# A two-level quantised Flamingo block: the last token tile, the first up group and the first down tile reworked

## Chip, cores and metric

The kernel runs on one core of one Trainium2 chip. The metric is the device time of one execution in microseconds; the time before is the median of three runs.

## What is computed

The input x is 2 batches of 2048 tokens with 512 features, 4096 tokens in all. A gated cross attention is added to it, and then a gated feed-forward network whose operands are rounded to 8-bit steps. The scale of each activation tensor is its largest absolute value over the *whole* tensor, so the network can't begin before the last token has left the attention, and the down projection can't begin before the last product of gate and up.

```python
def _act_fake_quant(x, clip_factor):
    scale = jax.nn.sigmoid(clip_factor) * jnp.max(jnp.abs(x)) / QMAX
    return jnp.clip(_ste_round(x / scale), -QMAX - 1.0, QMAX) * scale
...
xq = _act_fake_quant(x, clip_x[0])
gate = jnp.einsum('bsh,ih->bsi', xq, _weight_fake_quant(w_gate))
up = jnp.einsum('bsh,ih->bsi', xq, _weight_fake_quant(w_up))
h = _act_fake_quant(jax.nn.silu(gate) * up, clip_down[0])
return jnp.einsum('bsi,hi->bsh', h, _weight_fake_quant(w_down))
...
x = x + jnp.tanh(g_xattn[0]) * _L0_xattn_ref(_layernorm(x, axis=-1), ctx_768, mask_BxS2_bf1, ...)
x = x + jnp.tanh(g_ffn[0]) * _L0_ffn_ref(_layernorm(x, axis=-1), ...)
```

## The kernel before

The tokens are 32 tiles of 128 (NT = 32, one token per partition); x stays in SBUF as x1. There are three blocks of code, and all engines meet between them.

**Attention** goes over the tiles in slots: slot n does the scores of tile n, the outputs of tile n-1, the output projection of tile n-2 and the end of tile n-3, each engine in an order of its own written out in its `slot`. At the end of a tile DVE adds the projection to x1 (L562) and takes its statistics (bn_stats L573, bn_aggr L585); POOL makes reciprocal deviation and bias of them, rs2 and nb2 (`deviation2`, L357 to L362); ACT takes the absolute value of the normalised row (L424) and DVE its maximum, into xmax (L609). For the last tile nothing is left to run beside this. The projection of a tile is 12 matmuls of 512 columns (`project`, with `three` at L721 to L723: a product of two values that are each split into a high and a low part). The last tile's goes to the bank of the queries, p_q.

**Up** first makes one scale of the 32 columns of xmax: DVE reduces them (L1065), TensorE adds a diagonal matrix up over the partitions (L1185), DVE reduces again and works out sx, rsq, nbq and sgu (L1071 to L1078). TensorE runs matmuls meanwhile whose result nobody reads (`keep_warm`, L1178). Then the first group of four token tiles is made ready: ACT quantises to int8 (`quantise`, L1021), DVE casts to bf16 (L1135), TensorE transposes (`tile_transpose`, L1147), DVE copies the transposed tile from PSUM to xqT (`place`, L1129). Later groups go another way (POOL casts, L1015; a DMA transposes) while the group before is multiplied. Each of 8 groups has 11 steps of 8 matmuls with 512 columns (L1161), an activation (L1046), a product and its maximum (L1118, L1122). In the first two groups DVE, ACT and TensorE also quantise and transpose the down weights (L1103, L1032, L1171). Four of the eight groups of products are spilled to HBM.

**Down** makes one scale of the products in the same manner (L1266 to L1278) and then goes over 32 tiles: DVE quantises 128x1408 values to int8 (`quantise`, L1283), ACT casts them to bf16 (L1259) and asks for a spilled tile (L1261), TensorE multiplies in 11 matmuls of 512 columns (L1332), DVE scales out of PSUM (`scale_out`, L1289), POOL adds x1 (L1244), SP sends the tile out (L1235). Four output buffers go round, and TensorE has four banks. For the very last tile DVE adds instead of POOL (L1307). DVE's order in the loop is: quantise tile v+2, then scale out tile v.

## Time and profile before

| what | us |
|---|---|
| median of 3 runs (667.67 to 668.32) | 667.89 |
| the profiled execution's own time | 665.65 |
| its span in the profile | 663.9 |
| TensorE busy in the span | 634.2 (96%) |
| DVE busy | 507.3 (76%) |
| ACT busy | 331.9 (50%) |
| POOL busy | 166.5 (25%) |

The profiled execution is one more run, 2.24 us below the median, and what lies outside its span is 1.75 us. Matmuls overlap in the pipeline, and their ends are modelled, so the time of one matmul in a stream is read from the distance of two starts and not from its duration. The same holds for DVE and ACT where one instruction follows another without a wait: the next starts up to 0.1 us before the end shown. The attention ends at 412 us, up at 579 us.

### The profile page before, as it was taken

Reading aid. Unit: us, or ns where it says so; the run is one execution under the profiler, and the core shown is the slowest. Engines: PE = TensorE matmul, PEld = TensorE weight load, DVE = VectorE, ACT = ScalarE, POOL = GpSimd, SP = SyncE. Lnnn points to the kernel's source line nnn. Section 1 sums busy time; section 2 is a strip of 40 time slices with the busy share of each in tenths; the row PEclk is TensorE's granted clock in tenths of the full one; section 3 lists DMA queues with packets and bytes.
Section 4 is the critical chain, followed back from the end, with each engine's and each line's share of the span. In section 5 each row is a group of like instructions: output and inputs, shape, how many; then the busy total and the mean of one; then the engine's idle time right before and its main releaser. Section 6 shows DMA issues by size and latency. Waiting matters only on the chain. (4 is left out here: it accounts for less than half of the span.)

```text
span 663.9 us, 12956 instructions
## 1 busy us (share of the span) xinstructions
PE 634.2 (96%) x4035; PEld 479.8 (72%) x4035; DVE 507.3 (76%) x947; ACT 331.9 (50%) x511; POOL 166.5 (25%) x374
## 2 busy tenths in 40 slices
PE   6888999999999999999999997999999999899997
PEld 6578999999999999999999995444444444344443
DVE  4687878878787878877776755799888888866664
ACT  1455454545444554544443442677555554355553
POOL 5122231323232232211110111110111110047775
PEclk9999999999999999999999998999999999999999
DMA  6259311101102010100000001434765110089623
GB/s 224 95 160 305 94 48 25 48 24 40 31 25 47 24 47 24 33 1 1 1 2 1 1 1 41 150 142 81 207 207 197 24 32 17 0 308 395 273 110 117
DMA packets 49687, 59.83 MB, mean 90 GB/s; under 512 B 32084, under 2 KB 32238, under 8 KB 49646
## 3 DMA queue, kind: packets, MB, share of 16 engines
q1 hardware_dynamic: 43854, 42.52, 21.4%
q10 hardware_dynamic: 5792, 16.80, 7.1%
q8 instruction: 22, 0.36, 0.2%
q14 instruction: 19, 0.16, 0.1%
HBM read 32.50 MB, written 19.92 MB: 79 GB/s over the span
## 5 line engine op out<-in xcount | busy, mean ns | idle before, releaser
L523 DVE TENSOR_REDUCE sb_smax<-ps_s 128x8 f32<-128x616 f32 x64 | 51.1, 798 | 64.1 <-PE ps_s L760 63.9
L1161 PE MATMUL ps_g<-sb_xqT,sb_wgu 128*128 128x512 bf16 x352 | 90.3, 379 | 0.6 <-DVE sb_xqT L1129 0.5
L1161 PE MATMUL ps_u<-sb_xqT,sb_wgu 128*128 128x512 bf16 x352 | 90.3, 379 | 0.0
L1046 ACT ACTIVATE sb_silu<-ps_g,sb_sgu 128x512 f32<-128x512 f32 x88 | 60.5, 687 | 59.1 <-PE ps_g L1161 31.9
L429 ACT COPY sb_pT<-ps_p 128x512 f32<-128x512 f32 (+1 forms) x96 | 46.4, 521 | 70.1 <-PE ps_p L771 70.1
L721 PE MATMUL ps_q<-sb_xT_hi,sb_wq_hi 128*128 128x256 f32 x256 | 77.6, 303 | 2.0 <-DVE sb_q_lo L514 1.5
L782 PE MATMUL ps_o<-sb_vblk,sb_pT 128*128 (+4 forms) x640 | 79.0, 270 | 0.1
L1332 PE MATMUL ps_z<-sb_wdT,sb_hq 128*128 128x512 bf16 x352 | 76.1, 379 | 1.2 <-ACT sb_hq L1259 1.2
L782 PEld LDWEIGHTS ps_o<-sb_vblk,sb_pT 128*128 128x128 f32 (+1 forms) x640 | 76.8, 191 | 0.6 <-ACT sb_pT L429 0.3
L1118 DVE SCALAR_TENSOR_TENSOR sb_h<-ps_u,sb_sgu,sb_silu 128x512 f32<-128x512 f32 (+1 forms) x88 | 65.9, 749 | 14.8 <-PE ps_u L1161 13.7
L723 PE MATMUL ps_q<-sb_xT_hi,sb_wq_lo 128*128 128x256 f32 x256 | 72.3, 282 | 0.0
L722 PE MATMUL ps_q<-sb_xT_lo,sb_wq_hi 128*128 128x256 f32 x256 | 72.2, 282 | 0.0
L1244 POOL TENSOR_TENSOR sb_wgu<-sb_wgu,sb_x 128x512 f32<-128x512 f32 x31 | 53.8, 1737 | 52.9 <-DVE sb_wgu L1289 52.9
L1122 DVE TENSOR_REDUCE sb_hmax<-sb_h 128x1 f32<-128x512 f32 (+1 forms) x88 | 60.4, 686 | 7.6
L1332 PEld LDWEIGHTS ps_z<-sb_wdT,sb_hq 128*128 128x128 bf16 x352 | 34.4, 98 | 43.0 <-ACT sb_hq L1259 1.7
L1161 PEld LDWEIGHTS ps_u<-sb_xqT,sb_wgu 128*128 128x128 bf16 x352 | 34.4, 98 | 41.5 <-DVE sb_h L1118 0.5
L417 ACT CAST sb_oT_hi<-ps_x 128x512 fp32r<-128x512 f32 x31 | 18.2, 587 | 88.8 <-PE ps_x L805 88.8
L1161 PEld LDWEIGHTS ps_g<-sb_xqT,sb_wgu 128*128 128x128 bf16 x352 | 33.8, 98 | 39.4 <-DVE sb_xqT L1129 0.7
L1259 ACT CAST sb_hq<-sb_h 128x1408 bf16<-128x1408 int8 x32 | 43.6, 1365 | 34.8 <-DVE sb_h L1283 34.8
L529 DVE TENSOR_TENSOR sb_prob<-ps_s,sb_smax 128x616 f32<-128x616 f32 x64 | 51.0, 797 | 3.0
L721 PE MATMUL ps_y<-sb_wo_hi,sb_oT_hi 128*128 128x512 f32 x124 | 51.3, 414 | 1.1 <-DVE sb_wo_lo L605 1.1
L357 POOL TENSOR_TENSOR sb_ve<-sb_mvt,sb_eps 128x1 f32<-128x1 f32 x32 | 6.1, 190 | 180.3 <-DVE sb_mvt L585 180.3
(156 smaller groups left out, 1350.3 us busy)
## 6 DMA issues: line engine op xcount, KB each, us to landing
h_spill<-sb_h SPq DMA_DIRECT2D x4, 2816.0 KB, 9.5
sb_h<-h_spill ACTq DMA_DIRECT2D x16, 704.0 KB, 6.2
out_dram<-sb_wgu SPq DMA_DIRECT2D x32, 256.0 KB, 2.0
sb_x<-in_x_dram ACTq DMA_DIRECT2D x1, 4096.0 KB, 17.8
sb_w_in<-in_L_ffn_w_gate_dram SPq DMA_DIRECT2D x11, 256.0 KB, 2.7
sb_w_in<-in_L_ffn_w_up_dram SPq DMA_DIRECT2D x11, 256.0 KB, 2.6
sb_h<-in_L_ffn_w_down_dram SPq DMA_DIRECT2D x4, 704.0 KB, 5.9
sb_x<-in_x_dram SPq DMA_DIRECT2D x2, 1024.0 KB, 12.2
```

The costliest lines, as they stand in the source:

```text
L523: dve.tensor_reduce(smax[:, half, :].rearrange("p (g h) -> p g h", g=2), half_scores(), X, ALU.max).then_inc(v_max, 1)
L529: dve.tensor_tensor(prob[t % 2][:, half, :].rearrange("p (g h m) -> p g h m", g=2, h=HG), half_scores(), smax[:, half, :].rearrange("p (g ...
L721: pe.matmul(o, hi, rhi, start=first, stop=False)
L722: pe.matmul(o, hi, rlo, start=False, stop=False)
L723: return pe.matmul(o, lo, rhi, start=False, stop=last)
L782: last = pe.matmul(p_o[:, first:end + 1, :].rearrange("p h d -> p (h d)"), pT[rows, half * KB + j, :], vblk[rows, span(b), half, SLOT0[j]: ...
L1046: act.activation(silu[(j * KI + i) % 2][:, :, :].rearrange("p t n -> p (t n)"), p_g[(j * KI + i) % 2][:, :], ACT.Silu, scale=sgu[:, i:i + ...
L1118: dve.scalar_tensor_tensor(steps_h, p_u[(j * KI + i) % 2][:, :, :], sgu[:, KI + i:KI + i + 1], silu[(j * KI + i) % 2][:, :, :], ALU.mult, ...
L1122: dve.tensor_reduce(hmax[:, span(u)], steps_h, mybir.AxisListType.XY, ALU.max, apply_absolute_value=True).then_inc(v_hmax, 1)
L1161: last = pe.matmul(banks[(j * KI + i) % 2][:, :], wgu[:, what, k, i * P:(i + 1) * P], xqT[j][:, k, :], start=(k == 0), stop=(k == KD - 1))
L1244: pool.tensor_tensor(yd[k], yd[k], x1[:, span((v + RT) % NT), :].rearrange("p a d -> p (a d)"), ALU.add).then_inc(g_out, 1)
L1332: last = pe.matmul(p_z[k % 4][:, :], hq[k % 4][:, i, :], wdT[:, i, :], start=(i == 0), stop=(i == KI - 1))
```

## The change

It touches four places. (1) The last token tile is projected and finished by halves of 256 columns, the first in p_q, the second in the upper half of p_y, and DVE has a function of its own for it, `last_row`; slots 34 and 35 of DVE are replaced by it. ACT no longer takes the absolute value of this tile: DVE takes maximum and minimum of the row before it is normalised, normalises those four values, and takes the largest absolute value of them. (2) The first group's four tiles are quantised by ACT (tiles 0 and 2) and DVE (1 and 3), cast by POOL (0 and 2) and DVE (1 and 3), transposed in the order 1, 0, 3, 2 into four banks, and copied by ACT (1 and 3) and DVE (0 and 2). The four more buffers and two more banks are those of the down weights. (3) The first tile of each round of 16 in the down block is quantised, cast and multiplied in pieces of 512, 512 and 384 of its 1408 values, and DVE makes the second tile's quantisation ahead of the scale row dscale. (4) The last tile of each round is multiplied in two halves of 256 columns (22 matmuls in place of 11), scaled in two, and the very last one is added and sent out in two. SP's loop over the output transfers is written out.

```diff
-                            if c == 2 and runs(n - 4, NT):
+                            if c == 2 and runs(n - 4, NT - 1):
...
+                    def last_row():
+                        m = NT - 1
+                        for half, cols in enumerate(HALVES):
+                            part = x1[:, m, cols]
+                            dve.wait_ge(t_y, m + 1 + half)
+                            dve.tensor_tensor(part, y_half[half], part, ALU.add).then_inc(v_x1, 1)
+                            dve.wait_ge(v_x1, m + 1 + half)
+                            if half == 0:
+                                dve.wait_ge(v_st2, m)
+                            dve.bn_stats(bn2[:, half, :], part).then_inc(v_bn2, 1)
+                            if half == 0:
+                                for i, op in enumerate((ALU.max, ALU.min)):
+                                    dve.tensor_reduce(ends[:, half, i:i + 1], part, X, op).then_inc(v_ends, 1)
+                        dve.wait_ge(v_bn2, m + 2)
+                        dve.wait_ge(g_nb2, m)
+                        dve.bn_aggr(mvt[:, :], bn2[:, :, :]).then_inc(v_st2, 1)
+                        dve.wait_ge(a_abs, m)
+                        dve.tensor_reduce(xmax[:, m - 1:m], xabs[:, :], X, ALU.max).then_inc(v_xmax, 1)
+                        for i, op in enumerate((ALU.max, ALU.min)):
+                            dve.tensor_reduce(ends[:, 1, i:i + 1], x1[:, m, HALVES[1]], X, op).then_inc(v_ends, 1)
+                        dve.wait_ge(v_ends, 4)
+                        dve.wait_ge(g_nb2, m + 1)
+                        dve.tensor_scalar(ends_n[:, :, :], ends[:, :, :], rs2[:, m:m + 1], nb2[:, m:m + 1],
+                                          ALU.mult, ALU.add).then_inc(v_ends, 1)
+                        dve.wait_ge(v_ends, 5)
+                        dve.tensor_reduce(xmax[:, m:m + 1], ends_n[:, :, :], mybir.AxisListType.XY, ALU.max,
+                                          apply_absolute_value=True).then_inc(v_xmax, 1)
...
+                        if last_tile(m):
+                            for half, cols in enumerate(HALVES):
+                                if half:
+                                    pe.wait_ge(v_x1, m)
+                                for k in range(KD):
+                                    last = three(y_half[half], o_hi[:, k, :], o_lo[:, k, :],
+                                                 wo_hi[:, k, cols], wo_lo[:, k, cols], k == 0, k == KD - 1)
+                                last.then_inc(t_y, 1)
+                            return
...
+                    for i, n in enumerate((0, 2)):
+                        pool.wait_ge(a_xq8, i + 1)
+                        pool.tensor_copy(first_qb[n][:, :], first_q8[n][:, :]).then_inc(c_xqb, 1)
...
-                    for n in range(TG):
-                        quantise(n, n)
+                    for n in (0, 2):
+                        act.activation(first_q8[n][:, :], x1[:, n, :], ACT.Identity, bias=nbq[:, n:n + 1],
+                                       scale=rsq[:, n:n + 1]).then_inc(a_xq8, 1)
+                    for i in (0, 2):
+                        n = FIRST[i]
+                        act.wait_ge(t_t, i + 1)
+                        act.copy(xqT[0][:, :, n * P:(n + 1) * P], first_t[n][:, 0:KD, :]).then_inc(a_xqT, 1)
...
+                    dve.wait_ge(v_sx, 4)
+                    for i, n in enumerate((1, 3)):
+                        dve.tensor_scalar(first_q8[n][:, :], x1[:, n, :], rsq[:, n:n + 1], nbq[:, n:n + 1],
+                                          ALU.mult, ALU.add).then_inc(v_xq8, 1)
+                        dve.wait_ge(v_xq8, i + 1)
+                        dve.tensor_copy(first_qb[n][:, :], first_q8[n][:, :]).then_inc(v_xqb, 1)
                     dve.tensor_scalar(sgu[:, :], swgu[:, :], sx[:, :], None, ALU.mult).then_inc(v_sx, 1)
+                    for i in (1, 3):
+                        n = FIRST[i]
+                        dve.wait_ge(t_t, i + 1)
+                        dve.tensor_copy(xqT[0][:, :, n * P:(n + 1) * P], first_t[n][:, 0:KD, :]).then_inc(v_xqT, 1)
...
-                    def tile_transpose(n, t):
-                        wait(pe, c_xqb, n + 1)
-                        wait(pe, c_xqT, n - 1)
+                    def tile_transpose(n):
+                        pe.wait_ge(v_xqb if n % 2 else c_xqb, n // 2 + 1)
...
+                PIECES = [slice(0, 4), slice(4, 8), slice(8, KI)]
+                HALVES = [slice(0, D // 2), slice(D // 2, D)]
+                z_half = [p_z[(RT - 1) % 4][:, HALVES[0]], p_d[:, :, :].rearrange("p k n -> p (k n)")[:, HALVES[1]]]
...
+                        if v % RT == 0:
+                            for i, piece in enumerate(PIECES[:-1]):
+                                act.wait_ge(v_piece, v // RT * 2 + i + 1)
+                                act.copy(hq[0][:, piece, :], h8[0][:, piece, :]).then_inc(a_piece, 1)
...
+                        for half, cols in enumerate(HALVES):
+                            y = yd[k % NY][:, cols]
+                            if half == 0:
+                                dve.wait_ge(t_half, v // RT + 1)
+                            else:
+                                dve.wait_ge(t_z, v + 1)
+                            dve.tensor_tensor(y, z_half[half], dscale[:, cols], ALU.mult)\
+                               .then_inc(v_yd if half else v_half, 1)
+                            if v == 2 * RT - 1:
+                                if half:
+                                    dve.wait_ge(v_yd, KD + 2 * RT)
+                                else:
+                                    dve.wait_ge(v_half, 2)
+                                dve.wait_ge(g_out, 2 * RT - 1 + half)
+                                dve.tensor_tensor(y, y, x1[:, RT - 1, cols], ALU.add).then_inc(g_out, 1)
...
                     quantise(0, 0)
+                    quantise(1, 1)
                     dve.wait_ge(t_d, 1)
...
+                            if k == RT - 1:
+                                for half, cols in enumerate(HALVES):
+                                    for i in range(KI):
+                                        last = pe.matmul(z_half[half], hq[k % 4][:, i, :], wdT[:, i, cols],
+                                                         start=(i == 0), stop=(i == KI - 1))
+                                    last.then_inc(t_z if half else t_half, 1)
+                                continue
```

## Rows read from the trace of the kernel before

**Rows 1.** The chain that ended last, in order of time: start us, us, what.

```profile
583.58 76.16 PE ps_z L1332 x352
...
659.77 0.70 DVE sb_wgu L1289
...
660.49 0.69 DVE sb_wgu L1307
```

**Rows 2.** Groups by line: count, busy us, mean ns of one, idle before.

```profile
L1161 PE MATMUL ps_g<-sb_xqT,sb_wgu 128*128 128x512 bf16 x352 | 90.3, 379 | 0.6 <-DVE sb_xqT L1129 0.5
...
L1332 PEld LDWEIGHTS ps_z<-sb_wdT,sb_hq 128*128 128x128 bf16 x352 | 34.4, 98 | 43.0 <-ACT sb_hq L1259 1.7
```

**Rows 3.** Timeline, end of the attention: start us, us, engine, line, [idle before <-releaser].

```profile
405.98 0.65 DVE L609 TENSOR_REDUCE sb_xmax<-sb_xabs 128x1 f32<-128x512 f32 x1
...
407.19 0.69 DVE L562 TENSOR_TENSOR sb_x<-ps_q,sb_x 128x512 f32<-128x512 f32 x1 [0.56 <-PE ps_q L723]
...
408.64 0.18 DVE L585 BATCH_NORM_AGGREGATE sb_mvt<-sb_bn 128x2 f32<-128x6 f32 x1
...
410.16 0.81 ACT L424 ACTIVATE sb_xabs<-sb_x,sb_nb,sb_rs 128x512 f32<-128x512 f32 x1 [1.95 <-POOL sb_nb L362]
411.01 0.69 DVE L609 TENSOR_REDUCE sb_xmax<-sb_xabs 128x1 f32<-128x512 f32 x1 [1.61 <-ACT sb_xabs L424]
```

**Rows 4.** Timeline, queries of one tile, 256 columns: second and twelfth matmul of 12.

```profile
300.51 0.28 PE L722 MATMUL ps_q<-sb_xT_lo,sb_wq_hi 128*128 128x256 f32 x1
...
301.71 0.28 PE L723 MATMUL ps_q<-sb_xT_hi,sb_wq_lo 128*128 128x256 f32 x1
```

**Rows 5.** Groups by line: a DVE instruction over 256 columns, mean ns.

```profile
L542 DVE TENSOR_TENSOR sb_o_sb<-ps_o,sb_rden 128x256 f32<-128x256 f32 x64 | 26.7, 417 | 0.9
```

**Rows 6.** Timeline, start of up.

```profile
413.26 2.76 PE L1178 MATMUL ps_g<-sb_wgu 128*128 128x512 bf16 x6
...
414.69 2.93 ACT L1021 ACTIVATE sb_xq<-sb_x,sb_nbq,sb_rsq 128x512 int8<-128x512 f32 x4 [1.21 <-DVE sb_nbq L1077]
...
416.25 0.43 DVE L1135 CAST sb_xqb<-sb_xq 128x512 bf16<-128x512 int8 x1 [0.21 <-ACT sb_xq L1021]
...
418.66 0.42 DVE L1129 COPY sb_xqT<-ps_t 128x512 bf16<-128x512 bf16 x1 [0.16 <-PE ps_t L1147]
...
419.14 1.04 PE L1161 MATMUL ps_g<-sb_xqT,sb_wgu 128*128 128x512 bf16 x4 [0.52 <-DVE sb_xqT L1129]
```

**Rows 7.** Timeline, up: quantising and casting 512 values of the down weights.

```profile
427.31 0.48 DVE L1103 TENSOR_SCALAR sb_wd_i<-sb_h,sb_wd_inv 128x512 int8<-128x512 f32 x1
...
427.82 0.62 ACT L1032 CAST sb_wd_bf<-sb_wd_i 128x512 bf16<-128x512 int8 x1 [1.74 <-DVE sb_wd_i L1103]
```

**Rows 8.** POOL's two lines: durations in ns, minimum, median, maximum.

```profile
L1015 POOL CAST sb_xqb<-sb_xq x28: 610/613/614, 421.7 to 552.0; 128x512 bf16<-128x512 int8 x28
...
L1244 POOL TENSOR_TENSOR sb_wgu<-sb_wgu,sb_x x31: 1264/1766/1902, 587.1 to 658.2; 128x512 f32<-128x512 f32 x31
```

**Rows 9.** Timeline, start of down.

```profile
581.18 0.95 DVE L1283 TENSOR_SCALAR sb_h<-sb_h,sb_shi 128x1408 int8<-128x1408 f32 x1
...
582.16 1.36 ACT L1259 CAST sb_hq<-sb_h 128x1408 bf16<-128x1408 int8 x1 [5.00 <-DVE sb_h L1283]
```

**Rows 10.** Timeline, end of down: POOL's last add.

```profile
658.16 1.26 POOL L1244 TENSOR_TENSOR sb_wgu<-sb_wgu,sb_x 128x512 f32<-128x512 f32 x1 [1.11 <-DVE sb_wgu L1289]
```

**Rows 11.** DMA issues: count, KB each, median us to landing.

```profile
out_dram<-sb_wgu SPq DMA_DIRECT2D x32, 256.0 KB, 2.0
```

**Rows 12.** Stretches: us, busy of PE, PEld, DVE, ACT, POOL, PEclk, DMA share, GB/s.

```profile
416.00:417.00 1.00, 0.90 (x8) 0.62 (x8) 0.72 (x3) 1.00 (x3) 0.00 (x0) 0.50 1.01 389
417.00:418.00 1.00, 0.73 (x8) 0.30 (x5) 1.00 (x4) 0.62 (x1) 0.00 (x0) 0.90 0.94 383
...
590.00:620.00 30.00, 30.00 (x141) 13.62 (x139) 18.93 (x26) 17.36 (x13) 22.30 (x13) 1.00 1.02 395
```

**Rows 13.** Waits: who for whom, us in all, times, longest.

```profile
DVE sb_wgu L1289 <- DMA out_dram<-sb_wgu: 6.7, 7, 1.3
```

More of the change, by code:

```diff
@@ L124, in flamingo_block @@
                 bn1 = sb("bn1", [P, 6])
-                bn2 = sb("bn2", [P, 6])
+                bn2 = sb("bn2", [P, 2, 6])
+                ends = sb("ends", [P, 2, 2])
+                ends_n = sb("ends_n", [P, 2, 2])
                 xabs = sb("xabs", [P, D])
@@ L556, in slot @@
                             out_part(NT - 1)
+                        if isinstance(n, int) and n >= NT + 2:
+                            if n == NT + 2:
+                                last_row()
+                            return
                         if runs(n, NT):
@@ L561, in slot @@
                             wait(dve, t_y, m + 1)
-                            dve.tensor_tensor(row(m), y_bank(m), row(m), ALU.add).then_inc(v_x1, 1)
+                            dve.tensor_tensor(row(m), p_y[:, :], row(m), ALU.add).then_inc(v_x1, 1)
                             wait(dve, v_x1, m + 1)
@@ L572, in slot @@
                         if runs(m, NT):
-                            dve.bn_stats(bn2[:, :], row(m)).then_inc(v_bn2, 1)
+                            dve.bn_stats(bn2[:, 0, :], row(m)).then_inc(v_bn2, 1)
                         if runs(n - 2, NT - 1):
@@ L809, in project @@
                         wait(pe, v_olo, m + 1)
-                        if not last_tile(m):
-                            wait(pe, v_x1, m)
                         if isinstance(m, int) and m == 0:
                             pe.wait_ge(v_wo, 1)
-                        (o_hi, o_lo), bank = oT(m), y_bank(m)
+                        o_hi, o_lo = oT(m)
+                        if last_tile(m):
[6 more added lines that the diff above has]
+                                last.then_inc(t_y, 1)
+                            return
+                        wait(pe, v_x1, m)
                         for k in range(KD):
-                            last = three(bank, o_hi[:, k, :], o_lo[:, k, :],
+                            last = three(p_y[:, :], o_hi[:, k, :], o_lo[:, k, :],
                                          wo_hi[:, k, :], wo_lo[:, k, :], k == 0, k == KD - 1)
@@ L1019, in quantise @@
                     def quantise(n, t):
-                        wait(act, c_xqb, n - 1)
+                        if isinstance(n, int) and n < TG + 2:
+                            act.wait_ge(v_xqb if n % 2 else c_xqb, 1)
+                        else:
+                            wait(act, c_xqb, n - 3)
                         act.activation(xq8[t % 2][:, :], x1[:, span(n), :].rearrange("p a d -> p (a d)"), ACT.Identity,
@@ L1328, in _ @@
                             v = r * RT + k
-                            pe.wait_ge(a_hq, v + 1)
+                            if k:
+                                pe.wait_ge(a_hq, v + 1)
                             pe.wait_ge(v_yd, v + 1)
+                            if k == RT - 1:
+                                for half, cols in enumerate(HALVES):
+                                    for i in range(KI):
[3 more added lines that the diff above has]
+                                continue
                             for i in range(KI):
+                                if k == 0 and i in (PIECES[0].start, PIECES[1].start):
+                                    pe.wait_ge(a_piece, r * 2 + i // PIECES[0].stop + 1)
+                                if k == 0 and i == PIECES[2].start:
+                                    pe.wait_ge(a_hq, v + 1)
                                 last = pe.matmul(p_z[k % 4][:, :], hq[k % 4][:, i, :], wdT[:, i, :],
```

87 lines of the change are left out of this document (46 added, 41 removed).

## Prediction

> **What bounds the kernel now.** I read the chain of waits first. Its last part is TensorE's 352 matmuls of the down block, 76.16 us without a break, then DVE's scaling and adding of the last tile [rows 1]. The groups by line say the same of up: 0.6 us idle before 352 matmuls of 90.3 us busy [rows 2]. So an engine that gets faster inside these stages gives nothing; what counts is when a stage's first matmul starts, and what follows the last one. Then I read the timeline at four places. At the end of the attention, the last row's add starts at 407.19, and 4.5 us of handing on between DVE, POOL and ACT follow with no matmul beside them [rows 3]. At the start of up, four tiles go one after the other through ACT, DVE and TensorE, from 414.69 to 419.14 [rows 6]. At the start of down, one tile goes whole through DVE and then ACT, from 581.18 to 583.58 [rows 9, 1]. At the end, two whole DVE instructions and a transfer follow the last matmul [rows 1, 11]. All times below are on the old trace's axis, as if each place stood alone; the gains add up, since the three barriers and stages pass a shift on whole.
>
> **The last token tile.** 256-column matmuls of this kind start 1.20/10 = 0.12 us apart [rows 4], so the first half takes 12 x 0.12 = 1.44 us. I take the second half to end when the whole did: its product is at DVE at 407.2, the first half's at 405.8. But DVE is on the row before until 405.98 + 0.65 = 406.63 [rows 3]. From there it does six instructions over 256 columns ahead of bn_aggr: add, bn_stats, maximum, minimum, add, bn_stats. A DVE instruction of that width takes 0.417 [rows 5]: 2.5 us, to 409.1. So DVE, not TensorE, sets this, and bn_aggr ends at 409.2 where it ended at 408.64 + 0.18 = 408.82 [rows 3]: by itself the halving *loses* 0.4, with the extremes' two instructions in the middle of it. POOL's four steps and their hand-overs take 410.16 - 408.82 = 1.34 [rows 3], to 410.55. Beside them DVE has the maximum of tile 30 (0.65) and two extremes (0.83): 1.5 less a little overlap, no longer than POOL. What is removed comes now: ACT's 0.81 and DVE's 0.69 over the row, 410.16 to 411.70 [rows 3]. In its place stand two tiny DVE instructions, each about as long as bn_aggr's 0.18, with hand-overs 0.4: 410.95. **Gain 0.75**; bounds 0.4 (DVE runs 0.2 past POOL and the tiny ones cost 0.1 more each) and 1.0 (every second instruction overlaps the one before). ACT's wait on the last row goes away and nothing is queued behind it but the block's end.
>
> **The first up group.** nbq is there at 414.65, since ACT starts at 414.69 [rows 6]. ACT does tiles 0 and 2, 0.73 each: 415.5 and 416.2. DVE does tile 1 (0.48 as the same shape in rows 7, cast 0.43 as in rows 6) by 415.6 and tile 3 by 416.45, then sgu, 0.2. POOL casts 0 and 2 at 0.613 [rows 8]. TensorE ends its idle matmuls at about 415.9 [rows 6] and transposes 1, 0, 3, 2. Each takes about 0.45 until DVE or ACT can read: its clock is 0.50 in 416 to 417 [rows 12]. Alone on its ports, POOL would end tile 2 at 416.9; tile 2's transpose stands in the queue behind tile 3's and is through at 417.6, DVE's copy (0.42 [rows 6]) ends at 418.1, and the group starts 1.0 earlier than 419.14. But POOL isn't alone. Its add takes 1264 ns at best and 1766 at the median [rows 8], and the short one is the last, with no DVE quantisation beside it [rows 10]: half a microsecond lost beside a DVE quantisation of just the kind that the change puts here. I therefore let tile 0's cast begin when DVE's quantisation of tile 3 ends, 416.05: tile 0 cast at 416.7, tile 2 at 417.3; transposed 417.1 (0), 417.55 (3, queued behind it), 418.0 (2); copy to 418.45. **Gain 0.65**, bounds 0.2 (POOL held until DVE's whole run ends at 416.65, so everything 0.45 later) and 1.0 (no hold). ACT's two copies fall between and end by 418.2. Steps of group 1 wait on counts that are reached at the same points as before, so nothing there moves but with the group.
>
> The Trainium skill (SBUF — State Buffer, section on the two separate sides) has a harder rule: the port pair of DVE and GpSimd is an exclusive lock, and whichever starts first blocks the other fully. In rows 8 only POOL's side is seen. By the rule DVE's cast of tile 3 would wait for POOL too, the gain would be about 0.45, and the time 0.2 longer than I forecast.
>
> **The first down tile.** DVE's piece of 512 takes 0.48, ACT's 0.62 [rows 7]: 581.18 + 0.48 + 0.03 + 0.62 + 0.06 = 582.37 for the first matmul in place of 583.58 [rows 1]. Pieces two and three come 0.55 and 0.45 after it, and four matmuls last 4 x 76.16/352 = 0.87, so they are in time. The second tile is next: DVE's pieces (0.48, 0.48, 0.4) and 0.95 end at 583.4, ACT's 1.36 [rows 9] at 584.75; TensorE needs it at 582.37 + 2.38 = 584.75. That dscale moves behind it costs nothing: it is first wanted when tile 0 is done, and takes under 1 us. **Gain 1.2**, bounds 0.8 (each small instruction 0.1 dearer than its row and tile two late by the sum) and 1.3. In the second round DVE and ACT are two tiles ahead; the pieces' extra 0.4 is hidden by that lead.
>
> **The tail.** The first half of the last tile is ready half a tile, 1.19, ahead of 659.77. DVE scales it (0.42), but its add waits for POOL's add of tile 30, which ends at 658.16 + 1.26 = 659.42 [rows 10]. Nothing is behind the waiting DVE but the second half, whose product comes at 659.77. So: add 659.45 to 659.87, scale to 660.27, add to 660.70, against 661.18 [rows 1]: 0.48. The last transfer has 128 KB in place of 256. By the rate of rows 12, 395 GB/s, that is 0.33 less at most, and nothing at least, if a transfer of 2.0 [rows 11] is all latency; I take 0.15. **Gain 0.63**, bounds 0.1 (POOL's add as long as its median) and 0.85. SP's written-out loop I cost at nothing: SP waits for POOL most of the time.
>
> **The halves on TensorE.** 44 matmuls of 256 columns replace 22 of 512. Even shares would be 0.108 each; the nearest row, with heavier operands, has 0.12 [rows 4]: between 0 and 44 x 0.012 = 0.5 us. I take 0.1.
>
> Sum: 0.75 + 0.65 + 1.2 + 0.63 - 0.1 = 3.1 us. The profiled execution, 665.65 with a span of 663.9, would be 662.5 with 660.8. The median is 2.24 above that execution; the same 3.1 off 667.89 gives **664.8**.
>
> **Rivals.** *Weight loads show* (slower). A weight load takes 98 ns [rows 2], hidden under 512 columns. If 256 columns hid none of it, TensorE would pay 44 x 0.098 = 4.3 in a stage that it bounds: 3.2 - 4.3 gives 669.0. It decides from 3.2/44 = 0.073 per matmul. Against it: rows 4, with weight loads as dense. *The clock is late.* It rose between 417 and 418 [rows 12], over 1 us ahead of the first group. The group now starts 1.4 earlier on the clock's axis (0.75 + 0.65), at 417.7. If the rise comes 3 us later than the old one relative to that, the group runs that long at 1.2 GHz in place of 2.4 and loses half of it, 1.5: 666.3. If it rises sooner, transposes win a few tenths. *Down's start is not what sets it.* In 590 to 620 the DMA share is 1.02 at 395 GB/s, reloads and output together [rows 12], and DVE already waits 6.7 us in 7 times for output buffers [rows 13]. If TensorE, 1.2 earlier, runs into that, the 1.2 is given back: 666.0. Against it: TensorE didn't idle once behind those waits, and has four banks and two tiles in hand.
>
> **How the numbers follow.** Forecast 0.77, clock 0.08, down's start 0.08, weight loads 0.04, something not seen 0.03. About 0.2%, 1.34 us, is what a measurement can tell from no change, so faster means below 666.55. The forecast with its bounds lies there, and so do most of the two middle cases: 0.87; within 0.2%: 0.09; slower 0.04. All upper bounds together give 4.15, so low is 663.5; high takes in the down case and most of the clock case, 666.2.
>
> **What would show it.** Right: from the last add's start to up's first matmul 1.4 less; bn_aggr of the last row *later* than 408.82 relative to the projection before it; POOL's two casts late or longer than 613 ns; the first down matmul 1.2 us after DVE's first piece; still no TensorE idle in down; the end about 0.5 sooner after the last matmul. Wrong: half matmuls over 0.13 apart, clock 0.50 beyond the first group's start, or a TensorE gap in the first 38 us of down.

## The result and the profile after

The changed kernel takes **662.71 us** (median of 7 runs, 661.73 to 664.1). Seven runs of the kernel before, the three shown above and four more taken beside the changed kernel, have a median of 665.74 (665.3 to 668.32). The ratio is 0.9937 (0.9919 to 0.9955), a gain of 0.4 to 0.8%, so the change is faster by more than the 0.2% that the prediction gave a measurement. Forecast were 664.8 and a range of 663.5 to 666.2: the direction and the 3.1 us were right, and the time is 0.8 below the range.

One fact is needed to read these times: executions of the *kernel before* lie on two levels, 664.8 to 666.3 and 667.6 to 668.8. The three runs shown ahead of the prediction were all on the upper one, the profiled execution and the four later runs all on the lower.

**By stages.** The table cuts each profiled execution at the same events; each row is the mean of two executions of one kernel (the second pair came with the first experiments).

| stage, from event to event | before | after | gain | forecast |
|---|---|---|---|---|
| first query matmul to DVE's first instruction of up | 387.22 | 386.55 | 0.67 | 0.75 |
| to up's first matmul | 7.07 | 6.64 | 0.43 | 0.65 |
| to DVE's first instruction of down | 160.01 | 160.14 | -0.13 | 0 |
| to down's first matmul | 4.50 | 3.23 | 1.27 | 1.2 |
| to the end of DVE's last instruction | 77.61 | 77.27 | 0.34 | 0.48 - 0.1 |
| to the end | 2.67 | 2.18 | 0.49 | 0.15 |
| sum | 639.07 | 636.00 | 3.07 | 3.1 |

The experiments' profiles show how far such rows can be trusted, since most of them leave most stages alone. For the same code of the changed kernel the first row lies at 386.52 to 386.58, the second at 6.46 to 6.79, the fourth at 3.22 to 3.23, the fifth at 77.26 to 77.63 and the last at 2.17 to 2.19; the third lies at 160.05 to 160.28, but for one execution that is told of below. So the gains of 0.67, 1.27 and 0.49 are sure, the 0.43 may be 0.25 to 0.64, the 0.34 may be next to nothing, and the -0.13 is scatter.

Ahead of the first query matmul lie 23.8 to 25.3 us in the profiled executions that leave this part alone, whichever kernel ran. So single times differ by up to 1.5 before the first of these stages begins.

End of the attention in the timeline of the changed kernel (columns as in rows 3):

```profile
405.52 0.66 DVE L641 TENSOR_REDUCE sb_xmax<-sb_xabs 128x1 f32<-128x512 f32 x1
406.09 0.41 DVE L559 TENSOR_TENSOR sb_x<-ps_q,sb_x 128x256 f32<-128x256 f32 x1
406.54 0.43 DVE L563 BATCH_NORM_STATS2 sb_bn<-sb_x 128x6 f32<-128x256 f32 x1
406.89 0.73 DVE L566 TENSOR_REDUCE sb_ends<-sb_x 128x1 f32<-128x256 f32 x2
407.53 0.42 DVE L559 TENSOR_TENSOR sb_x<-ps_y,sb_x 128x256 f32<-128x256 f32 x1
407.98 0.43 DVE L563 BATCH_NORM_STATS2 sb_bn<-sb_x 128x6 f32<-128x256 f32 x1
408.44 0.21 DVE L569 BATCH_NORM_AGGREGATE sb_mvt<-sb_bn 128x2 f32<-128x12 f32 x1
...
409.12 0.73 DVE L573 TENSOR_REDUCE sb_ends<-sb_x 128x1 f32<-128x256 f32 x2
...
409.77 0.19 POOL L362 TENSOR_TENSOR sb_nb<-sb_nmean,sb_rs 128x1 f32<-128x1 f32 x1
410.07 0.29 DVE L576 TENSOR_SCALAR sb_ends_n<-sb_ends,sb_rs,sb_nb 128x4 f32<-128x4 f32 x1 [0.22 <-POOL sb_nb L362]
410.40 0.16 DVE L579 TENSOR_REDUCE sb_xmax<-sb_ends_n 128x1 f32<-128x4 f32 x1
```

DVE runs without a gap from 405.52 to bn_aggr: no row of that stretch has a bracket with a releaser. TensorE's last matmul of the second half starts at 406.52, a microsecond before DVE takes that half. So DVE sets this part, not TensorE, as the prediction had it. From the end of L641 (406.18) to that of bn_aggr (408.65) it is 2.47; the prediction had 409.2 - 406.63 = 2.57 for the same, and before it was 408.82 - 406.63 = 2.19 [rows 3]. POOL, not the extremes, releases L576. Where ACT's and DVE's passes over the row stood [rows 3], L576 and L579 stand, 410.07 to 410.56.

Start of up, the same view:

```profile
413.55 0.81 ACT L1113 ACTIVATE sb_xq<-sb_x,sb_nbq,sb_rsq 128x512 int8<-128x512 f32 x1 [1.21 <-DVE sb_nbq L1136]
413.56 0.55 DVE L1139 TENSOR_SCALAR sb_xq<-sb_x,sb_rsq,sb_nbq 128x512 int8<-128x512 f32 x1
414.13 0.43 DVE L1142 CAST sb_xqb<-sb_xq 128x512 bf16<-128x512 int8 x1
414.43 0.61 POOL L1059 CAST sb_xqb<-sb_xq 128x512 bf16<-128x512 int8 x1 [3.38 <-ACT sb_xq L1113]
414.48 0.84 DVE L1139 TENSOR_SCALAR sb_wd_i<-sb_x,sb_rsq,sb_nbq 128x512 int8<-128x512 f32 x1
415.13 0.66 POOL L1059 CAST sb_wd_bf<-sb_wd_i 128x512 bf16<-128x512 int8 x1
415.35 0.72 DVE L1142 CAST sb_wd_bf<-sb_wd_i 128x512 bf16<-128x512 int8 x1
416.13 0.81 PE L1203 MATMUL ps_w<-sb_identb,sb_wd_bf 128*128 128x128 bf16 x8 [0.40 <-DVE sb_wd_bf L1142]
416.98 0.42 DVE L1147 COPY sb_xqT<-ps_w 128x512 bf16<-128x512 bf16 x1 [0.44 <-PE ps_w L1203]
417.55 0.81 PE L1218 MATMUL ps_g<-sb_xqT,sb_wgu 128*128 128x512 bf16 x3 [0.61 <-DVE sb_xqT L1147]
```

POOL is on time (0.61 and 0.66, where rows 8 have 0.613) and DVE is lengthened: its quantisation takes 0.84 beside POOL's cast and 0.55 alone (second row), its cast 0.72 against 0.43. TensorE then waits for DVE's tile 3 (the bracket of L1203).

Start of down, the same view; the first matmul is 1.20 after DVE's first piece, against 2.40 in [rows 9, 1]:

```profile
579.79 0.88 DVE L1355 TENSOR_SCALAR sb_h<-sb_h,sb_shi 128x512 int8<-128x512 f32 x2
580.32 1.14 ACT L1325 CAST sb_hq<-sb_h 128x512 bf16<-128x512 int8 x2 [4.53 <-DVE sb_h L1355]
580.99 2.33 PE L1433 MATMUL ps_z<-sb_wdT,sb_hq 128*128 128x512 bf16 x10
```

The end, the same view:

```profile
654.63 1.36 PE L1424 MATMUL ps_z<-sb_wdT,sb_hq 128*128 128x256 bf16 x11
655.67 1.27 POOL L1308 TENSOR_TENSOR sb_wgu<-sb_wgu,sb_x 128x512 f32<-128x512 f32 x1 [1.10 <-DVE sb_wgu L1365]
655.83 1.36 PE L1424 MATMUL ps_d<-sb_wdT,sb_hq 128*128 128x256 bf16 x11
656.10 0.42 DVE L1374 TENSOR_TENSOR sb_wgu<-ps_z,sb_dscale 128x256 f32<-128x256 f32 x1 [0.51 <-PE ps_z L1424]
657.04 0.43 DVE L1382 TENSOR_TENSOR sb_wgu<-sb_wgu,sb_x 128x256 f32<-128x256 f32 x1 [0.52 <-POOL sb_wgu L1308]
...
657.83 0.42 DVE L1382 TENSOR_TENSOR sb_wgu<-sb_wgu,sb_x 128x256 f32<-128x256 f32 x1
658.29 0.33 SPq L1300 DMA_DIRECT2D out_dram<-sb_wgu  x1
```

DVE's first add waits for POOL's add of tile 30 (the bracket of L1382). The last transfer (L1300) is issued 0.04 after the end of DVE's last instruction. In the kernel before that was 0.21: DVE ended at 661.18 [rows 1], and its timeline has

```profile
661.39 0.33 SPq L1235 DMA_DIRECT2D out_dram<-sb_wgu  x1
```

The eleven half matmuls start 1.20/11 = 0.109 apart. In the groups by line (columns as in rows 2) nothing stands idle ahead of TensorE's down matmuls:

```profile
L1433 PE MATMUL ps_z<-sb_wdT,sb_hq 128*128 128x512 bf16 x330 | 71.6, 379 | 0.0
L1424 PE MATMUL ps_z<-sb_wdT,sb_hq 128*128 128x256 bf16 x22 | 2.7, 273 | 0.0
```

The two half transfers among the DMA issues (as in rows 11; the 31 whole ones still take 2.0):

```profile
out_dram<-sb_wgu SPq DMA_DIRECT2D x2, 128.0 KB, 1.8
```

And the stretches around the first barrier (columns as in rows 12). Full clock is back by 417.0, half a microsecond ahead of up's first matmul:

```profile
414.00:416.00 2.00, 1.73 (x11) 0.80 (x8) 1.93 (x5) 1.66 (x3) 1.27 (x2) 0.50 1.03 389
416.00:417.00 1.00, 0.81 (x8) 0.65 (x8) 0.56 (x4) 0.24 (x1) 0.00 (x0) 0.71 0.96 394
417.00:418.00 1.00, 0.45 (x3) 0.24 (x4) 0.41 (x1) 0.34 (x1) 0.00 (x0) 1.00 1.04 428
```

### The profile page after: what moved, and what is told of

Same layout as the page of the kernel before. It is cut to its first block and busy times, and to the rows that moved or that the text cites. A ratio compares the mean times of both kernels' runs of the same rounds, so it can differ in the third digit from the quotient of the medians.

```text
span 660.4 us, 12948 instructions
## 1 busy us (share of the span) xinstructions
PE 633.8 (96%) x4069; PEld 482.7 (73%) x4069; DVE 510.6 (77%) x959; ACT 331.5 (50%) x514; POOL 167.9 (25%) x376
## 5 line engine op out<-in xcount | busy, mean ns | idle before, releaser
L1433 PE MATMUL ps_z<-sb_wdT,sb_hq 128*128 128x512 bf16 x330 | 71.6, 379 | 0.0
L1433 PEld LDWEIGHTS ps_z<-sb_wdT,sb_hq 128*128 128x128 bf16 x330 | 32.1, 98 | 39.1 <-ACT sb_hq L1325 0.5
L1328 ACT CAST sb_hq<-sb_h 128x1408 bf16<-128x1408 int8 (+1 forms) x32 | 42.0, 1312 | 27.5 <-DVE sb_h L1358 27.4
```

The source lines that it names most:

```text
L1433: last = pe.matmul(p_z[k % 4][:, :], hq[k % 4][:, i, :], wdT[:, i, :], start=(i == 0), stop=(i == KI - 1))
```

## Experiments

Every kernel here computes all that the reference asks for; some do idle matmuls (whose result nobody reads) beside it. Line numbers in profiles are those of the kernel named.

### Both kernels again, and the clock held up at the first barrier

Two unchanged kernels, and each with 24 (after) or 31 (before) idle matmuls behind the last projection and 11 in place of 6 behind the barrier:

```diff
+                        if isinstance(n, int) and n == NT + 1:
+                            for _ in range(24):
+                                last = pe.matmul(p_x[:, 0, :], identf[:, :], identf[:, :], start=True, stop=True)
+                            last.then_inc(t_warm, 1)
...
-                    keep_warm(6)
+                    keep_warm(11)
```

> The kernel before, once more, as a zero measurement and for a second profile of it. Theory 1 (two levels of the clock): single times stand at two levels, about 665.5 and 667.9, whichever kernel runs, and the forecast hung a change worked out from a 665.65 execution on a median of 667.89 that was taken wholly at the upper level; the ratio here is 1.000 with an interval as wide as the mix of levels makes it (0.997 to 1.003). Rival (the terms of the sum are too small, the base was right): all times of one chip stand at one level, within 0.5 us.

> The changed kernel, once more. Theory 1: times at 662.2 and at 664.1, mean clock 0.995 to 0.997 in the first and 0.991 to 0.992 in the second; if the profile falls on the upper level, its clock is 0.50 for some 3 us longer than in the first trace, at the start of up or at the start of the kernel, and the stage there is 1.5 to 2 us longer. Rival: times within 0.5 us of each other, ratio 0.9953 (3.1 us) or less.

> The changed kernel with TensorE kept at work from the end of the last projection to the barrier (24 more idle matmuls) and 11 in place of 6 in up. Theory 1, with the clock lost at the start of up: clock 1.00 from 400 to 420, transposes about 0.2 shorter each, up's first matmul 0.2 to 0.4 sooner after DVE's first instruction of up (6.66 in the changed kernel's trace), and no time at an upper level: all within 0.6 us of about 661.9. If the upper level comes from the start of the kernel: the first matmul is sooner all the same, but times still stand at two levels 2 us apart.

> The kernel before with the same (31 more idle matmuls, 11 for 6). Theory 1, clock lost at the start of up: one level, 665.2 to 665.6, since only transposes get shorter there and DVE and ACT set their pace; 3.1 to 3.6 above the changed kernel with the same addition. If the upper level comes from the start of the kernel: two levels 2 us apart, as without.

Measured: before 665.43 (664.79 to 666.32, 12 runs, none on the upper level), after 662.29 (661.48 to 664.84, 8 runs), ratio of after 0.9948 (0.9927 to 0.9969). With idle matmuls: after 664.24, ratio 0.997 (0.9956 to 0.9984); before 667.21, ratio 1.002 (1.0002 to 1.0038). Both got slower, by 1.95 and 1.78, and the timeline of the changed kernel with them says why (PEq is TensorE's sequencer, here at the barrier):

```profile
407.13 5.52 PE L895 MATMUL ps_x<-sb_identf 128*128 128x128 f32 x48
...
412.99 0.19 DVE L1128 TENSOR_REDUCE sb_am<-sb_xmax 128x1 f32<-128x32 f32 x1 [1.95 <-PEq L112]
```

24 instructions of fp32 show as 48 matmuls of 0.115 us each and outlast DVE: the barrier waits for TensorE (1.95 in the bracket, where the changed kernel has 0.34). My size was wrong, not yet the idea: from DVE's first instruction of up to its first matmul it is 6.15 at full clock in place of 6.61; with both kernels at full clock the change gains 6.71 - 6.15 = 0.56 there.

The expected single level came for the changed kernel (663.71 to 664.89). It did not come for the kernel before: 9 of its 12 executions with idle matmuls took 666.75 to 667.65, and 3 took 669.39 to 670.42 at a mean clock of 0.997. So holding the clock at the first barrier alone does not remove every upper level, and what made these three stays open.

Of 31 plain executions of the kernel before, taken beside these kernels, 23 took 664.8 to 666.0 at a mean clock of 0.991 or 0.994, and 8 took 667.7 to 668.8 at 0.987 to 0.991.

### One part of the change at a time

Halves only: ACT and DVE pass over the last row as before. Ends only: the last row is projected and added whole, maximum and minimum taken of 512 columns. No POOL: ACT casts tiles 0 and 2, DVE makes all four copies. One send: the last tile goes out in one transfer.

```diff
halves only
+                        dve.wait_ge(a_abs, m + 1)
+                        dve.tensor_reduce(xmax[:, m:m + 1], xabs[:, :], X, ALU.max).then_inc(v_xmax, 1)
...
ends only
+                        dve.tensor_tensor(part, p_q[:, :, :].rearrange("p i n -> p (i n)"), part, ALU.add).then_inc(v_x1, 1)
...
no POOL
-                        pool.tensor_copy(first_qb[n][:, :], first_q8[n][:, :]).then_inc(c_xqb, 1)
+                        act.copy(first_qb[n][:, :], first_q8[n][:, :]).then_inc(c_xqb, 1)
...
one send
-                    for half, cols in enumerate(HALVES):
-                        sp.wait_ge(g_out, 2 * RT + half)
-                        sp.dma_start(out_v[:, RT - 1, cols], yd[NY - 1][:, cols]).then_inc(o_out[NY - 1], 16)
+                    sp.wait_ge(g_out, 2 * RT + 1)
+                    sp.dma_start(out_v[:, RT - 1, :], yd[NY - 1]).then_inc(o_out[NY - 1], 16)
```

> The changed kernel with the last row's maximum taken as before (ACT's absolute value over the row, DVE's maximum), the halves kept. Measure: from the first query matmul to DVE's first instruction of up, 387.2 before and 386.55 in the changed kernel. My reading (DVE sets the last row; halving without the extremes between gains about 0.3, and the rest of the 0.65 is the removed pass over the row): 386.9. Rival (the gain is all from halving): 386.6. Rival (halving loses even alone): 387.2 or more.

> The changed kernel with the last tile projected and added whole, and the row's maximum taken from its two extremes. Same measure. My reading: bn_aggr ends as early as before, but maximum of tile 30 and two whole-row extremes (2.0 on DVE) outlast POOL's 1.34, so 386.75, 0.2 worse than the changed kernel. Rival (halving is worth nothing): 386.5. Rival (halving is the gain): 387.0 or more.

> The changed kernel with POOL out of the first up group: ACT casts its two tiles itself, DVE copies all four transposed tiles. Measure: from DVE's first instruction of up to the first matmul of the first group, 7.07 before, 6.64 changed. Port reading (DVE's second quantisation and cast took 0.84 and 0.72 in place of 0.55 and 0.43 because POOL was casting): they are back at 0.55 and 0.43, and the measure is 6.2 to 6.4. Rival (they are long for another reason, such as their buffers or the DMA into SBUF): 0.84 and 0.72 again.

> The changed kernel with the last tile sent in one transfer of 256 KB after both halves are added. Measure: from DVE's last instruction to the end of the span, 2.70 before, 2.19 changed. If the half-size transfer is what shortened it: 2.5 to 2.7. If SP's written-out loop is (no register work ahead of the transfer): 2.2 to 2.3.

One execution each, beside one of the kernel before of 665.39; the stages tell more than the totals (662.13, 664.5, 663.06, 662.94).

**The last row.** From the first query matmul to DVE's first instruction of up: 387.22 before, 386.87 with halves only, 386.57 with ends only, 386.55 with both. The same code lies within 0.06 in this row, so one execution is enough here. The extremes alone bring all of the gain; the halves alone bring half of it, and nothing on top. DVE's timeline with ends only shows that the whole row costs no more than the halves did:

```profile
407.66 0.69 DVE L558 TENSOR_TENSOR sb_x<-ps_q,sb_x 128x512 f32<-128x512 f32 x1 [0.51 <-PE ps_q L750]
408.39 0.69 DVE L561 BATCH_NORM_STATS2 sb_bn<-sb_x 128x6 f32<-128x512 f32 x1
...
409.78 1.27 DVE L568 TENSOR_REDUCE sb_ends<-sb_x 128x1 f32<-128x512 f32 x2
411.09 0.29 DVE L571 TENSOR_SCALAR sb_ends_n<-sb_ends,sb_rs,sb_nb 128x2 f32<-128x2 f32 x1
```

Both extremes fit behind the statistics, beside POOL's four steps; there is then no bracket before L571, so DVE is just the last.

**A second fall of the clock.** The same execution was 1.4 longer from up's first matmul to down (161.64, where the others have 160.05 to 160.28). Nothing was edited there. Its stretches:

```profile
416.00:417.00 1.00, 0.43 (x5) 0.23 (x4) 0.97 (x2) 0.65 (x2) 0.72 (x2) 1.00 1.07 377
417.00:418.00 1.00, 0.62 (x8) 0.45 (x8) 0.76 (x4) 0.42 (x1) 0.00 (x0) 1.00 0.93 372
418.00:419.00 1.00, 0.62 (x2) 0.28 (x3) 0.23 (x1) 0.17 (x1) 0.00 (x0) 0.76 1.03 417
419.00:421.00 2.00, 2.00 (x6) 0.76 (x5) 0.00 (x0) 0.76 (x2) 0.00 (x0) 0.50 0.69 284
```

The clock had been back at 1.00 and fell again just as the first group began, after TensorE had idled 0.4 to 0.6 of each microsecond between the transposes. Six matmuls in 2 us stand where full clock has nine or ten. The mean clock of this execution, 0.995, is that of the profiled changed kernel: there it was 0.50 for 6.8 us in one piece, here for 3.4 and again 3.4. Its 664.5 is 2.25 above the 662.25 of that profile, and the stages say where: 1.43 in up, 0.98 ahead of the first query matmul (25.34 against 24.36), -0.19 in the first up group.

**POOL.** Without its casts DVE's four instructions are back at 0.55, 0.43, 0.54, 0.43:

```profile
415.08 0.54 DVE L1134 TENSOR_SCALAR sb_wd_i<-sb_x,sb_rsq,sb_nbq 128x512 int8<-128x512 f32 x1
415.65 0.43 DVE L1137 CAST sb_wd_bf<-sb_wd_i 128x512 bf16<-128x512 int8 x1
416.37 0.62 ACT L1113 CAST sb_wd_bf<-sb_wd_i 128x512 bf16<-128x512 int8 x1
417.04 0.40 PE L1198 MATMUL ps_w<-sb_identb,sb_wd_bf 128*128 128x128 bf16 x4 [0.51 <-ACT sb_wd_bf L1113]
```

and ACT, with two casts more, is the last. The stage takes 6.46, and the changed kernel's own profiles have 6.46 to 6.79: POOL's help costs DVE about as much as it saves ACT.

**The send.** With one transfer, 2.49 stand after DVE's last instruction, against 2.18 for two halves and 2.67 before (the expectation's 2.70 was misread). So the half transfer brings 0.31: the last half lands 1.70 after its issue, the whole one 2.01. The other 0.18 is in both kernels with SP's transfers written out one by one, and it lies between DVE's end and the issue, 0.03 here against 0.21 above:

```profile
658.21 0.43 DVE L1381 TENSOR_TENSOR sb_wgu<-sb_wgu,sb_x 128x256 f32<-128x256 f32 x1
658.67 0.33 SPq L1299 DMA_DIRECT2D out_dram<-sb_wgu  x1
```

In the loop two register instructions of SP stand in that gap.

### Filling TensorE's gaps

Four more kernels. *Start*: fewer idle matmuls ahead of the attention (24 to 15), since in every trace they end later than DVE's operand. *Warm*: 15 idle matmuls behind the last projection, so few that they end before DVE, and matmuls of the keep_warm kind between the transposes. *Before fill*: such a matmul after each transpose in the kernel before, nothing else. *Best*: start and warm, POOL casts tile 0 alone and ACT tile 2 (*mix*), sgu behind DVE's first copy.

```diff
start
-                    keep_warm(24)
+                    keep_warm(15)
...
warm
-                    keep_warm(6)
-                    for n in FIRST:
+                    keep_warm(11)
+                    for n, more_warm in zip(FIRST, (1, 2, 0, 2)):
                         tile_transpose(n)
+                        if more_warm:
+                            keep_warm(more_warm)
...
before fill
                         tile_transpose(n, n)
+                        keep_warm(1)
...
mix
+                    act.wait_ge(a_xq8, 2)
+                    act.wait_ge(c_xqb, 1)
+                    act.copy(first_qb[2][:, :], first_q8[2][:, :]).then_inc(c_xqb, 1)
```

> The changed kernel with 15 in place of 24 idle matmuls at the very start, ahead of the key projection. Theory: in every trace so far the key projection's operands are ready at 12.5 to 12.7 and its first matmul starts at 13.46 to 14.89, when the idle matmuls end, and that spread goes unshortened into the end. Then the first key matmul is at 12.6 to 13.7, the first query matmul at 23.1 to 24.1 (24.36 changed), and the time 0.6 to 1.3 lower at the same share of upper-level runs. Rival (the weights' load, not the idle matmuls, sets it): the first key matmul stays at 13.5 or later, time as the changed kernel's 662.3.

> The changed kernel with TensorE at work through the first barrier (15 idle matmuls that end before DVE does), 11 for 6 in up, and idle matmuls between the transposes. Theory: the upper level, 2 us above, is the clock falling to 0.50 once more at the first group, as seen at 418.4 to 421.5 in the run with the extremes alone, after TensorE had idled between transposes; with no such idling the clock is 1.00 from 400 to 425 in the profile, up's first matmul comes 6.1 to 6.3 after DVE's first instruction of up, the stage of up lasts 160.1, and no time stands above 663.0: all 661.3 to 662.6. Rival (the upper level comes from the start alone): times at two levels still.

> The kernel before with one idle matmul after each of the four transposes of the first group and nothing else. Theory: no time above 666.5 in some ten, where 8 of 31 of the kernel before stood at 667.7 to 668.8; the lower level as before, 665.2 to 665.9. Rival (the upper level isn't made at the first group): two or three of ten at 667.7 or more.

> The changed kernel with both (start and clock) and with ACT casting tile 2 in place of POOL, which keeps only tile 0. Theory: DVE's second cast back at 0.43, second quantisation still 0.84; up's first matmul 5.6 to 5.9 after DVE's first instruction of up; start as in the first run here; time 660.2 to 660.9, all at one level, 4.8 to 5.4 below the kernel before. Rival (ACT's three instructions and two copies become the chain of the first group): 6.1 or more there, and 660.8 to 661.4.

| kernel | median (lowest to highest), runs | ratio to before (interval) |
|---|---|---|
| start | 662.73 (660.8 to 663.08), 7 | 0.9946 (0.9927 to 0.9966) |
| warm | 661.53 (661.32 to 662.27), 6 | 0.9935 (0.9914 to 0.9956) |
| before fill | 665.92 (664.95 to 666.54), 12 | 0.9994 (0.9981 to 1.0008) |
| best | 661.41 (660.08 to 661.6), 6 | 0.9926 (0.9904 to 0.9947) |

Of the 18 executions of the kernel before taken beside these, 6 lay at 667.6 to 668.5, of the 12 with filled gaps none; their median is not lower, since the lower level stayed. Twelve are few: of the 12 unedited ones in the first experiment none lay there either, so this alone does not show that the fill removes the level. *Warm* ran at a mean clock of 1.0 or 0.999 each time and spread over 0.95 us. *Start* brought its 1.3 in the profile (the query matmuls begin at 23.06 after 24.36), but four of its seven executions had a clock of 0.991 or 0.992 and took 662.7 to 663.1, against 660.8 to 662.1 at 0.995, so its median is no lower than the changed kernel's 662.71. *Best* was held back by a place that I had not touched; the stretches of its second barrier:

```profile
576.00:577.00 1.00, 0.96 (x4) 0.68 (x4) 0.97 (x5) 0.00 (x0) 0.00 (x0) 0.62 0.02 8
577.00:579.00 2.00, 2.00 (x10) 1.65 (x8) 1.82 (x7) 0.63 (x2) 0.00 (x0) 0.50 0.00 0
579.00:580.00 1.00, 1.00 (x6) 0.62 (x6) 1.00 (x3) 0.96 (x3) 0.00 (x0) 0.68 0.00 0
```

The clock fell there too, and down's first matmul came 4.55 after DVE's first instruction, where 3.23 is the rule. TensorE is busy in every microsecond from 577 to 580: at half clock the matmuls of the scale row (1.91 from 577.68, where the same ones take 1.16 at full clock in the later *best*) and three idle ones were still ahead of the first real one, whose first piece ACT had cast by 579. In the kernel before the same fall costs little: one of its profiles has the clock at 0.50 from 579.3 to 582.8, and down's first matmul at 4.55 in place of 4.44, since there it waits for a whole tile to be cast.

### The second barrier as well

Eight idle matmuls ahead of the second barrier (*down*), alone on the changed kernel, and in full sets: *before, all* (17 idle matmuls, fill, start, down), *after, all* (warm, start, down), *best* (after, all, and mix).

```diff
down
                     groups(pe, group)
+                    pe.wait_ge(a_silu, NG * KI - 1)
+                    for _ in range(8):
+                        last = pe.matmul(p_g[0][:, :], wgu[:, 0, 0, 0:P], wgu[:, 0, 0, 0:G],
+                                         start=True, stop=True)
+                    last.then_inc(t_warm, 1)
```

> The changed kernel with TensorE kept at work at the second barrier alone. If the upper level of the changed kernel (about one execution in four at 664.0 to 664.8) is made at the first up group: still one in four there, the others at 662.2. If it is made at the second barrier: none above 663.2.

> The kernel before with the same. Theory: 23.1 + 387.2 + 6.7 + 160.0 + 4.45 + 77.6 + 2.7 = 661.75 of span, 663.6 us, one level. The change by itself, with the clock out of the way, is then 3.3 against the run before this (0.9950); rival (the change is worth more because it also spares clock losses): below 2.8 here.

> The changed kernel as it is, with TensorE kept at work at the three places (start, both barriers). Theory: 23.1 + 386.55 + 6.15 + 160.06 + 3.23 + 77.27 + 2.17 = 658.5 of span, 660.3 us, all at one level (within 0.6).

> The last version (start, first barrier, first group's casts) with TensorE also kept at work from the last up matmul to the second barrier (8 idle matmuls). Theory: the run before it lost 1.3 between DVE's first instruction of down and the first down matmul (4.55 for 3.23), because the clock fell to 0.50 from 576.4 to 579.7 after TensorE's wait at the second barrier; now it is 3.2 there, the clock 1.00 throughout, and the time 660.0, all within 0.6. Rival (something else in down): 4.5 again, 661.4.

| kernel | median (lowest to highest), runs | ratio to before (interval) | mean clock |
|---|---|---|---|
| after, down | 663.03 (662.09 to 663.69), 6 | 0.9955 (0.9937 to 0.9973) | 0.995 to 0.997 |
| before, all | 664.14 (663.85 to 665.09), 12 | 0.9974 (0.9963 to 0.9985) | 0.997 to 1.0 |
| after, all | 660.58 (660.52 to 661.34), 6 | 0.9921 (0.9904 to 0.9938) | 0.997 to 1.0 |
| best | 660.33 (660.23 to 661.04), 6 | 0.9916 (0.9899 to 0.9933) | 0.997 to 1.0 |

With the clock held at both barriers each kernel has one level, spread over 0.8 to 1.2 us, and the change is worth 664.14 - 660.58 = 3.56. What spread is left is in part the clock at a third place. The profiled executions of *before, all* (664.81, median 664.14) and of *best* (660.95, median 660.33) had it at 0.50 for 3.4 us near the start of the attention. The stage from the first query matmul took 388.04 and 387.19 there, where the same kernels have 387.2 and 386.5 without that fall; *after, all*, profiled at 660.53, had no fall and 386.54. In *best*:

```profile
35.00:36.00 1.00, 0.71 (x3) 0.71 (x4) 0.97 (x3) 0.73 (x1) 0.19 (x1) 0.50 0.19 28
```

*Best* starts up 5.86 after DVE's first instruction (6.15 in *after, all*, 6.64 in the changed kernel) and down 3.23 after. At its second barrier the clock now holds:

```profile
576.00:577.00 1.00, 0.68 (x3) 0.13 (x2) 0.50 (x3) 0.00 (x0) 0.00 (x0) 1.00 0.00 0
577.00:579.00 2.00, 1.97 (x14) 1.50 (x14) 1.90 (x10) 0.00 (x0) 0.00 (x0) 1.00 0.01 4
```

*Best* beats both kernels: its slowest run is below the fastest of the changed one.

## Why the prediction was right in size and wrong in the time

**The step that failed** is "The median is 2.24 above that execution; the same 3.1 off 667.89 gives 664.8". It took the 2.24 for an offset that every execution has beside its profile. It is the distance of two levels of the same kernel. Of the 66 executions of the kernel before taken beside the timed experiments, 17 lay at 667.6 to 668.8 and 49 at 664.8 to 666.1, with none between. The upper ones had mean clocks of 0.987 to 0.991, the lower ones 0.991 to 0.994. What separates them is therefore not read off the mean clock alone: three of the upper ones had 0.991, as had 26 of the lower. A clock that is lower by 0.004 over 664 us means 5.3 us more at half speed, and half of that is lost where TensorE sets the time: 2.7, an estimate near the 2.24. From the execution whose rows were read the forecast was 662.5, and 662.25 was measured for the profiled one. Forecast and range should have had both bases, 662.5 and 664.8.

That the size of 3.1 came out is in part luck: the first two stages of up gave 0.35 less than forecast and the end 0.34 more.

That the levels are the clock's is shown in one direction: where idle matmuls hold it at both barriers, 24 executions of three kernels had no second level. Where it fell in each run on the upper level is not shown: timed runs give only a mean clock, and no profile of the kernel before fell on the upper level. The profiles show three places besides the first barrier, where it falls in every profile without idle matmuls there: the first up group (1.4 lost in up), the second barrier (1.3 lost in the changed kernel, 0.1 in the one before) and the start of the attention (0.65 and 0.8). Two runs of the changed kernel, at 664.21 and 664.84 with a clock of 0.995, look like the one of 664.5 above, a fall in two pieces and a late start; they were not profiled, so this is not shown. Whether *down* alone removes the changed kernel's runs above 664 stays open: four of 15 without it, none of 6 with it.

**The last token tile**, 0.75 forecast, 0.67 measured. DVE set it, bn_aggr came later, POOL released the tiny pair, each as worked out. But the credit was not divided right: ends only has the same 386.57, so the removed passes and the extremes are the gain, and the halves are a detour. The sentence that the halving by itself loses 0.4 held, at 2.47 - 2.19 = 0.28, for DVE's order with the extremes in it; halves without them gained 0.35.

**The first up group**, 0.65 forecast, 0.43 measured, inside the bounds of 0.2 and 1.0. The step that failed was "I therefore let tile 0's cast begin when DVE's quantisation of tile 3 ends": POOL was not held, DVE was, by 0.29 twice, and tile 3 was last instead of tile 2. The Trainium skill (SBUF — State Buffer, section "🔬 SBUF: two separate sides") says that where DVE and GpSimd want the port pair that they share, the one that comes later waits until the other is through. By that rule the prediction had 0.45. That DVE loses time beside POOL bears it out; the gain does not decide, since it is 0.43 here, 0.56 with both kernels at full clock, and scatters by 0.3. "Fully" it does not block: DVE started at 414.48, POOL's cast ran to 415.04, and a full wait would give 0.56 + 0.55 = 1.11, where 0.84 was measured.

The rest of the scatter goes with the clock: full clock was back 5.68 and 5.95 after DVE's first instruction of up in the executions with 6.66 and 6.79, and by 4.82 in those with 6.46 and 6.47; without any fall it is 6.15.

**The first down tile**, 1.2 forecast, 1.27 measured; nothing later gave it back.

**The tail**, 0.48 and 0.15 forecast. DVE's part is 0.34: POOL's last add started 74.68 after down's first matmul where it had been 74.58 [rows 10, 1], and DVE's add began 0.10 after its end, where I had 0.03. The end is 0.49, where 0.15 was forecast: the half transfer is 0.31 of it, just inside the bound of 0.33 that I set by the rate, and 0.18 goes with the written-out sends, costed at nothing. I had named SP's waiting as the reason; the last send waits for nobody's work but DVE's, so what SP does between that and its issue is on the path, 0.21 with the loop and 0.04 without.

**The halves on TensorE**: 0.109 apart, under the 0.12 taken as a bound; against half of a whole matmul, 0.108, the 44 cost some 0.05, an estimate, where 0.1 was taken. The Trainium skill (TensorE: Matmul & The Clock Gate, section "Wait — 56ns, not 53.3ns?") gives the distance of two starts at full clock as columns over 2.4 GHz and about 2.5 ns; 0.109 for 256 columns is an estimate worked out from it, and the trace agrees.

**The rivals.** *Weight loads show* fell: 0.109 apart, no idle. *Down's start is not what sets it* fell: no idle in the 330 matmuls, and the 1.27 arrived at the end. *The clock is late* fell as I put it, since full clock was back at 417.0 in the profile, but its price was real: a fall at the first group cost 1.4 in one execution (1.5 forecast).

## What to carry to other kernels

Where a profiled execution stands away from the median of the runs, find out what separates them before the difference is carried over: a second level of the times is a base, not an offset. And look at where the clock fell, not only at its mean: one execution with the same mean lost 1.4 more. At a barrier, ask whether TensorE idles; a few idle matmuls, short enough to end before the engine that everyone waits for, brought the changed kernel from 662.71 to 660.58 here together with a better start (*after, all*), and its runs from a spread of 2.4 us to one of 0.8. And count on GpSimd's share of a burst only where VectorE isn't the one that the burst waits for: here its two casts gained nothing.

## Not expected

- The clock fell a second time in one execution, some 3 us after its return: 1.00 in 416 to 418, with TensorE busy 0.43 and 0.62 of these two microseconds, and 0.50 in 419 to 421.
- A 128-column fp32 matmul of this kind shows as two of 0.115 us, so 24 of them last 5.52.
- DVE lost about 0.29 to each cast of POOL: 0.55 to 0.84 for float to int8, 0.43 to 0.72 for int8 to bf16.
- Two register instructions in SP's loop, ahead of the last transfer, cost 0.18 at the end of the kernel.
